# An expert layer on TensorE: tokens as the stationary operand, the activation turned back by four transposes

## The chip, the cores and the metric

One Trainium2 chip, one of its cores. The metric is the device time of one execution, in microseconds (us). Everything is computed in 32-bit floats, the routing masks apart. Engines are called TensorE (PE in the rows; PEld is its loading of the stationary operand), VectorE (DVE), ScalarE (ACT), GpSimd (POOL) and SyncE (SP, which here only issues DMAs).

## The reference

The input is (64, 2, 4096). A convolution and a projection make 64 x 128 tokens of 256 features. Then comes a selective state-space block with a residual, and then a mixture of experts with a residual. Only the last concerns this change:

```python
h = _L0_tok_ref(x, ...)                              # (64, 128, 256)
h = h + _L0_attn_ref(_layernorm(h), ...)             # state-space block
h = h + _L0_ffn_ref(_layernorm(h), w_gate, wi, wg, wo)

def _L0_ffn_ref(x, w_gate, wi, wg, wo):              # 8 experts, the best 2 of them for each token
    gates = softmax(einsum('btc,ce->bte', x, w_gate))
    ...                                              # combine = the gates of the best two, else 0
    for e in range(E):
        up = x_flat @ wi[e]                          # 256 -> 512
        gate = x_flat @ wg[e]                        # 256 -> 512
        y = silu(gate) * up @ wo[e]                  # 512 -> 256
        out = out + combine_flat[:, e:e + 1] * y
```

## The kernel before

The first two thirds of the time are the convolution, the state-space block and the router, in 16 groups of 512 tokens. During them each token's normalised row is written to DRAM twice, into the region of each of its two experts (`expert_rows`, with the token's number and its gate value as two more columns). The change touches none of that.

The last third is the expert layer. The rows are read back in tiles of 128 tokens that all belong to one expert; there are at most NT = 135 such tiles, and the program always runs 135. All weights of the 8 experts lie in SBUF (`arena`, seen as `w_moe`: per expert 2 x 512 columns of gate weights, 2 x 512 of up weights, 4 x 256 of down weights). A table `tab` in SBUF gives each tile its expert and its first row; an engine that needs the expert reads it into a register (`value_load`, TENSOR_LOAD in the order of instructions).

For tile t the five engines do this, each in its own order and tied by semaphores:

- SyncE loads the 128 rows (`load_tile`, four buffers `xg`, named `delta` in the rows).
- TensorE turns the rows, two transposes of 128x128 (`turn_tile`, L1699), so that features lie on partitions. ScalarE copies the result to SBUF (`evac_x`, L1026).
- TensorE makes the gate product and the up product (`hidden`, L1705). The stationary operand is a 128x128 block of weights, the moving one the turned tokens, 128 columns. With 4 blocks of hidden features and 2 of input features that is 8 matmuls for gate and 8 for up, and hidden features come out on partitions.
- The stationary operand needs a fixed address here, so VectorE first copies the expert's gate weights and up weights (128x1024 each) into the buffers `gate_w` and `up_w` (`copy_weights`, L1395 and L1399; `yz` and `u` in the rows). TensorE waits for them by `gate_copied` and `up_copied`.
- ScalarE applies silu to the gate product (`silu`, L1032); VectorE multiplies it by the up product (`gated`, L1408), which gives `act`, part of `z` in the rows.
- TensorE multiplies `act`, as it lies, by the down weights, 4 matmuls of 256 columns (`down`, L1718), so that tokens come out on partitions. ScalarE scales by the gate value (`weigh`, L1040).
- GpSimd adds the 128 rows onto the output in DRAM by an indirect DMA (`add_tile`, L668), each after the one before has landed (`added`).

TensorE's order in the stage is: turn tile t+1, gate of t, up of t, down of t-1. The loop body holds four tiles; one tile's piece is repeated four times with other buffers. The buffers `pg`, `pu`, `py`, `xgt`, `sg`, `act` exist twice. Bank 7 of PSUM is free in this stage.

A matmul of 32-bit floats appears in the trace as two loads and two matmul records, a transpose as one of each: 8 matmuls are "x16", 4 of them "x8", 2 transposes "x2".

Of the kernel before, what the change touches and what calls it, by code (L numbers as in the profile page):

```python
# [13 lines left out]
P = 128  # L14
# [3 lines left out]
def audio_tower(nc, x, W_embed, b_embed, W_proj, b_proj, W_in, conv_w, conv_b, W_xproj, w_dt, b_dt, A_log,  # L18
                D_param, W_out, w_gate, wi, wg, wo, out):
    B, CI, L = x.shape  # L20
    CM, _, KW = W_embed.shape
    PAD = KW // 2
    T = W_proj.shape[0]
# [6 lines left out]
    NK = C // P  # L30
# [3 lines left out]
    E = w_gate.shape[1]  # L34
    H = wi.shape[2]
    NH = H // P
# [9 lines left out]
    NT = (2 * TOKENS - E) // P + E  # L46
# [13 lines left out]
    with ExitStack() as ctx:  # L60
        def sb(name, shape, dt=F32):
            return ctx.enter_context(nc.sbuf_tensor(name, shape, dt))

        def sem(name):
            return ctx.enter_context(nc.semaphore(name))
# [4 lines left out]
        ident = sb("ident", [P, P])  # L70
# [29 lines left out]
        w_moe = arena[:, :].rearrange("p (e m) -> p e m", e=E)  # L100
# [3 lines left out]
        u = sb("u", [P, NCH, GT])  # L104
        z = sb("z", [P, NCH, GT])
        yz = sb("yz", [P, NCH, GT])
# [50 lines left out]
        tab = sb("tab", [1, 2, NT + 4], I32)  # L157
        pad_at = sb("pad_at", [1, E], I32)
        pad_row = sb("pad_row", [P, ROW])
        XB = 4  # L160
        xg = [flat(delta[:, :, :])[:, i * ROW:(i + 1) * ROW] for i in range(XB)]
        xgt = [xnt[:, i, 0:C] for i in range(2)]
        sg = [xn2t[:, i, :] for i in range(2)]
        act = [z[:, 2 + i, :] for i in range(2)]
        gate_w = [yz[:, 2 * i:2 * i + 2, :].rearrange("p c t -> p (c t)") for i in range(2)]
        up_w = [u[:, 2 * i:2 * i + 2, :].rearrange("p c t -> p (c t)") for i in range(2)]
        yt = [hres[:, i, :] for i in range(2)]
        tok_id = [sb(f"tok_id{i}", [P, 1], U32) for i in range(XB)]
        tok_w = [sb(f"tok_w{i}", [P, 1]) for i in range(XB)]
# [1 line left out]
        psum = ctx.enter_context(nc.psum_tensor("psum", [P, 8, 512], F32))  # L171
# [24 lines left out]
        pg = [psum[:, 0, :], psum[:, 1, :]]  # L196
        pu = [psum[:, 2, :], psum[:, 3, :]]
        py = [psum[:, 4, 0:C], psum[:, 5, 0:C]]
        px = psum[:, 6, :]

        s_emb = sem("s_emb")
        s_par = sem("s_par")
# [84 lines left out]
        w_loaded = sem("w_loaded")  # L287
# [6 lines left out]
        gate_full = sem("gate_full")  # L294
        up_full = sem("up_full")
        silu_ready = sem("silu_ready")
        act_ready = sem("act_ready")
        gate_copied = sem("gate_copied")
        up_copied = sem("up_copied")
        y_full = sem("y_full")  # L300
        y_ready = sem("y_ready")
        added = sem("added")
# [757 lines left out]
        def _(dve):  # L1060
# [285 lines left out]
            base = ROUTER * G  # L1346
# [36 lines left out]
            def meta(i, k):  # L1383
                dve.wait_ge(tile_loaded[k], (16 * (i // XB + 1)) if isinstance(i, int) else (i - k) * (16 // XB) + 16)
                if not (isinstance(i, int) and i < XB):
                    dve.wait_ge(added, 16 * (i - XB + 1))
                nc.vector.tensor_copy(tok_id[k][:, :], xg[k][:, C:C + 1].bitcast(U32))
                nc.vector.tensor_copy(tok_w[k][:, :], xg[k][:, C + 1:C + 2]).then_inc(meta_ready, 1)

            def copy_weights(i, k):  # L1390

                e = dve.value_load(tab[0:1, 0, bass.ds(i, 1)], min_val=0, max_val=E - 1)
                if not (isinstance(i, int) and i < 2):
                    dve.wait_ge(gate_full, i - 1)
                nc.vector.tensor_copy(gate_w[k % 2], w_moe[:, bass.ds(e, 1), 0:NK * H].rearrange("p a h -> p (a h)"))\  # L1395
                    .then_inc(gate_copied, 1)
                if not (isinstance(i, int) and i < 2):
                    dve.wait_ge(up_full, i - 1)
                nc.vector.tensor_copy(up_w[k % 2],  # L1399
                                      w_moe[:, bass.ds(e, 1), NK * H:2 * NK * H].rearrange("p a h -> p (a h)"))\  # L1400
                    .then_inc(up_copied, 1)

            def gated(i, k):
                dve.wait_ge(silu_ready, i + 1)
                dve.wait_ge(up_full, i + 1)
                if not (isinstance(i, int) and i < 2):
                    dve.wait_ge(y_full, i - 1)
                nc.vector.tensor_tensor(act[k % 2], pu[k % 2], sg[k % 2], ALU.mult).then_inc(act_ready, 1)  # L1408

            def tiles(i, last):  # L1410
                number = 3 if last else XB
                for k in range(number):
                    if not (last and k == number - 1):
                        copy_weights(i + k + 1, (k + 1) % XB)
                    meta(i + k, k)
                    gated(i + k, k)

            dve.wait_ge(w_loaded, 16 * 3 * E)
            copy_weights(0, 0)
            tiles(0, False)  # L1420
            with dve.Fori(XB, NT - 3, XB) as i:
                tiles(i, False)
            tiles(NT - 3, True)

        @block.tensor
        def _(pe):
# [4 lines left out]
            for j in range(NJ):  # L1431
                last = nc.tensor.transpose(bank_a[:, j * T:(j + 1) * T], wp_sb[:, j * P:(j + 1) * P], ident[:, :])
# [261 lines left out]
            def turn_tile(i, k):  # L1694
                pe.wait_ge(tile_loaded[k], (16 * (i // XB + 1)) if isinstance(i, int) else (i - k) * (16 // XB) + 16)
                if not (isinstance(i, int) and i < 1):
                    pe.wait_ge(xgt_ready, i)
                for q in range(NK):
                    last = nc.tensor.transpose(px[:, q * P:(q + 1) * P], xg[k][:, q * P:(q + 1) * P], ident[:, :])  # L1699
                last.then_inc(xg_turned, 1)  # L1700

            def hidden(i, k, w, dst, done):
                for j in range(NH):
                    for q in range(NK):
                        last = nc.tensor.matmul(dst[k % 2][:, j * P:(j + 1) * P],  # L1705
                                                w[k % 2][:, q * H + j * P:q * H + (j + 1) * P],
                                                xgt[k % 2][:, q * P:(q + 1) * P],
                                                start=(q == 0), stop=(q == NK - 1))
                last.then_inc(done, 1)

            def down(i, k, e):
                pe.wait_ge(act_ready, i + 1)
                if not (isinstance(i, int) and i < 2):
                    pe.wait_ge(y_ready, i - 1)
                for q in range(NH):
                    w = w_moe[:, bass.ds(e, 1), 2 * NK * H + q * C:2 * NK * H + (q + 1) * C]\
                        .rearrange("p a h -> p (a h)")
                    last = nc.tensor.matmul(py[k % 2], act[k % 2][:, q * P:(q + 1) * P], w,  # L1718
                                            start=(q == 0), stop=(q == NH - 1))
                last.then_inc(y_full, 1)  # L1720

            def expert(i):
                return pe.value_load(tab[0:1, 0, bass.ds(i, 1)], min_val=0, max_val=E - 1)

            def tiles(i, first, last):
                number = 3 if last else XB
                for k in range(number):
                    t = i + k
                    e = None if first and k == 0 else expert(t - 1)
                    if not (last and k == number - 1):  # L1730
                        turn_tile(t + 1, (k + 1) % XB)
                    pe.wait_ge(xgt_ready, t + 1)
                    pe.wait_ge(gate_copied, t + 1)
                    if not (isinstance(t, int) and t < 2):
                        pe.wait_ge(silu_ready, t - 1)
                    hidden(t, k, gate_w, pg, gate_full)

                    pe.wait_ge(up_copied, t + 1)
                    if not (isinstance(t, int) and t < 2):
                        pe.wait_ge(act_ready, t - 1)  # L1740
                    hidden(t, k, up_w, pu, up_full)
                    if not (first and k == 0):
                        down(t - 1, (k - 1) % XB, e)

            turn_tile(0, 0)
            tiles(0, True, False)
            with pe.Fori(XB, NT - 3, XB) as i:
                tiles(i, False, False)
            tiles(NT - 3, False, True)
            down(NT - 1, 2, expert(NT - 1))  # L1750
    return nc

# [24 lines left out]
```

## Time and profile before

| | |
|---|---|
| median of 3 runs | 2680.39 us (2678.02 to 2681.0) |
| the profiled execution | 2680.39 us, its span 2678.6 us |
| TensorE busy | 2491.4 us (93% of the span) |
| VectorE busy | 2042.0 us (76%) |
| GpSimd busy | 1944.1 us (73%) |
| ScalarE busy | 1465.2 us (55%) |

The shares of busy time are averages over two different stages. Up to about 1920 us VectorE and GpSimd are as full as TensorE; after it VectorE is busy for about three tenths of the time and TensorE without a break. The end of a matmul record is modelled and reaches beyond the start of the next, so the cost of a chain of matmuls is read from where it starts to where the next chain starts, not from its busy time. In the timeline a row that stands for several records gives the start of the first and the time until the modelled end of the last.

### The profile page before, as it was taken

What the parts mean: (1) busy time and instruction counts of PE and PEld (TensorE: products, weight loads), DVE (VectorE), ACT (ScalarE), POOL (GpSimd) and SP (SyncE); (2) the same over time, 40 slices, a digit from 0 to 9 for tenths busy, and PEclk for the clock granted to TensorE, in tenths of its full rate; (3) what the DMA queues carried; (4) which work ended last, traced back from release to release, by engine and by line L of the source; (5) the groups of instructions that cost most, each with busy time, mean ns of one, the idle gap of its engine ahead of it and who ended that gap; (6) DMA issues with size and microseconds to landing.
All of it is one profiled execution on the core that took longest, in us unless ns stands there. A gap on an engine that the chain in (4) does not pass through costs nothing. (4 is left out here: it accounts for less than half of the span.)

```text
span 2678.6 us, 35269 instructions
## 1 busy us (share of the span) xinstructions
PE 2491.4 (93%) x10676; PEld 1523.5 (57%) x10677; DVE 2042.0 (76%) x2163; ACT 1465.2 (55%) x2940; POOL 1944.1 (73%) x944
## 2 busy tenths in 40 slices
PE   4799999999999999999999999987499999999998
PEld 2234444444444444444444444433499999999998
DVE  0599999999999999999999999999333333333333
ACT  2676767767677676776767767764122222222222
POOL 1598999999999999999999999998322222222222
PEclk9899999999999999999999999998699999999999
DMA  1321414224142241422414224131622223222322
GB/s 43 143 95 63 151 39 151 104 74 152 41 150 106 71 152 42 151 104 71 152 42 152 104 69 151 41 142 65 203 47 47 47 47 48 47 47 46 47 46 33
DMA packets 125319, 236.06 MB, mean 88 GB/s; under 512 B 46289, under 2 KB 93426, under 8 KB 108834
## 3 DMA queue, kind: packets, MB, share of 16 engines
q1 hardware_dynamic: 98198, 200.42, 22.1%
q0 software_dynamic: 25984, 34.36, 7.5%
q8 instruction: 44, 0.72, 0.1%
q14 instruction: 57, 0.47, 0.1%
q10 hardware_dynamic: 1036, 0.09, 0.0%
HBM read 182.09 MB, written 53.65 MB: 88 GB/s over the span
## 5 line engine op out<-in xcount | busy, mean ns | idle before, releaser
L564 POOL TENSOR_TENSOR arena<-u,arena 128x2048 f32<-128x2048 f32 x255 | 1156.0, 4534 | 29.4 <-DVE psum L1108 24.7
L1108 DVE TENSOR_TENSOR_SCAN psum<-psum,arena 128x1024 f32<-128x1024 f32 x416 | 950.9, 2286 | 76.0 <-ACT psum L861 73.3
L1548 PE MATMUL psum<-hc,ident 128*128 128x512 f32 x1664 | 812.1, 611 | 65.0 <-DVE hc L1142 64.8
L861 ACT ACTIVATE psum<-delta,a_neg 128x508 f32<-128x508 f32 x1024 | 654.7, 671 | 0.0
L668 POOL DMA_INDIRECT out_dram<-hres,tok_id x135 | 210.2, 1557 | 548.2 <-ACT hres L1040 500.8
L1548 PEld LDWEIGHTS psum<-hc,ident 128*128 128x128 f32 x1664 | 307.3, 194 | 458.2 <-issue 326.9
L1142 DVE TENSOR_TENSOR hc<-psum,arena 128x1024 f32<-128x1024 f32 x416 | 507.6, 1220 | 9.1
L1408 DVE TENSOR_TENSOR z<-psum,xn 128x512 f32<-128x512 f32 x135 | 93.3, 691 | 432.7 <-issue 320.7
L855 ACT ACTIVATE psum<-zeros 128x8 f32<-128x8 f32 x512 | 89.5, 175 | 367.2 <-DVE hc L1142 329.5
L1040 ACT ACTIVATE hres<-psum,tok_w 128x256 f32<-128x256 f32 x135 | 64.1, 475 | 400.4 <-PE psum L1718 385.5
L1501 PE MATMUL psum<-xi,diag_cw 128*128 128x512 f32 x512 | 253.8, 620 | 31.3 <-ACT xi L752 31.3
L1705 PE MATMUL psum<-xnt,yz 128*128 128x128 f32 x2160 | 264.9, 276 | 0.0
L1705 PE MATMUL psum<-xnt,u 128*128 128x128 f32 x2160 | 263.9, 275 | 0.0
L1718 PE MATMUL psum<-arena,z 128*128 x1080 | 255.3, 379 | 0.0
L1470 PE MATMUL psum<-xnt,w_in_sb 128*128 128x512 f32 x512 | 246.2, 604 | 8.8 <-ACT z L836 6.2
L1705 PEld LDWEIGHTS psum<-xnt,yz 128*128 128x128 f32 x2160 | 253.6, 193 | 0.1
L1705 PEld LDWEIGHTS psum<-xnt,u 128*128 128x128 f32 x2160 | 252.8, 192 | 0.0
L1718 PEld LDWEIGHTS psum<-arena,z 128*128 128x128 f32 x1080 | 195.0, 190 | 20.9
L1501 PEld LDWEIGHTS psum<-xi,diag_cw 128*128 128x128 f32 x512 | 97.3, 192 | 162.2 <-issue 113.9
L1470 PEld LDWEIGHTS psum<-xnt,w_in_sb 128*128 128x128 f32 x512 | 98.1, 193 | 136.9 <-issue 118.2
L1032 ACT ACTIVATE xn<-psum 128x512 f32<-128x512 f32 x135 | 80.6, 597 | 161.6 <-PE psum L1705 161.6
L596 POOL DMA_INDIRECT expert_rows<-row,slot x120 | 120.2, 1002 | 36.9 <-issue 30.0
(199 smaller groups left out, 2760.8 us busy)
## 6 DMA issues: line engine op xcount, KB each, us to landing
arena<-ssm_rows SPq DMA_DIRECT2D x128, 1024.0 KB, 5.8
delta<-expert_rows SPq DMA_DIRECT2D x135, 129.0 KB, 2.0
h_saved_rows<-hnew SPq DMA_DIRECT2D x16, 512.0 KB, 6.8
hres<-h_saved_rows SPq DMA_DIRECT2D x16, 512.0 KB, 3.5
out_dram<-h SPq DMA_DIRECT2D x16, 512.0 KB, 2.9
draw<-ssm_rows SPq DMA_DIRECT2D x16, 256.0 KB, 3.3
arena<-in_L_ffn_wg_dram SPq DMA_DIRECT2D x8, 512.0 KB, 9.9
arena<-in_L_ffn_wi_dram SPq DMA_DIRECT2D x8, 512.0 KB, 10.4
```

The lines of the kernel that those rows point to most:

```text
L564: pool.tensor_tensor(dBx[k % 2], rep, b_rep[:, q * QN:(q + 1) * QN, :], ALU.mult).then_inc(dbx_ready, 1)
L596: pool.indirect_dma_start(out=rows_dram[:, :], out_offset=bass.IndirectOffsetOnAxis(ap=slot[:, k, b:b + 1], axis=0), in_=row[:, b, :], in_ ...
L668: pool.indirect_dma_start(out=out.rearrange("b o l -> (b o) l"), out_offset=bass.IndirectOffsetOnAxis(ap=tok_id[k][:, 0:1], axis=0), in_=y ...
L861: last = nc.scalar.activation(o, d, ACT.Exp, scale=a_neg[:, c, n:n + 1])
L1108: nc.vector.tensor_tensor_scan(out_, h, src, 0.0, ALU.mult, ALU.add).then_inc(scan_done, 1)
L1142: nc.vector.tensor_tensor(flat(hc[n % 2][:, :, :]), flat(dA[k % 2]), flat(c_rep[:, 2 * j:2 * j + 2, :]), ALU.mult).then_inc(hc_ready, 1)
L1408: nc.vector.tensor_tensor(act[k % 2], pu[k % 2], sg[k % 2], ALU.mult).then_inc(act_ready, 1)
L1470: last = nc.tensor.matmul(dst, w_in_sb[:, k, c * P:(c + 1) * P], xnt[:, k, :], start=(k == 0), stop=(k == NK - 1))
L1501: last = nc.tensor.matmul(dst, diag_cw[:, c, k, :], xi[c % 2][:, :, k:k + T], start=(k == 0), stop=(k == TAPS - 1))
L1548: last = nc.tensor.matmul(yacc[c % 2], ident[:, :], state[:, i, :], start=False, stop=(nth_sum[k] == LAST_SUM[c] and i == 1))
L1705: last = nc.tensor.matmul(dst[k % 2][:, j * P:(j + 1) * P], w[k % 2][:, q * H + j * P:q * H + (j + 1) * P], xgt[k % 2][:, q * P:(q + 1) * ...
L1718: last = nc.tensor.matmul(py[k % 2], act[k % 2][:, q * P:(q + 1) * P], w, start=(q == 0), stop=(q == NH - 1))
```

## The change

Gate and up products are made the other way round: the turned tokens are the stationary operand (two blocks of 128x128), the weights the moving one, 512 columns a time, read in place from `w_moe` by the expert's register. The copies into `gate_w` and `up_w` go. The product now comes out with tokens on partitions, and so `act` does too. The down product needs it with hidden features on partitions, so TensorE turns `act` by four transposes into bank 7 (`turn_act`) and VectorE copies the bank into the new buffers `actt` (`evac_at`). TensorE's new order is: turn tile t+1, gate of t, turn `act` of t-1, up of t, down of t-1.

```diff
-            def copy_weights(i, k):
-
-                e = dve.value_load(tab[0:1, 0, bass.ds(i, 1)], min_val=0, max_val=E - 1)
...
-                nc.vector.tensor_copy(gate_w[k % 2], w_moe[:, bass.ds(e, 1), 0:NK * H].rearrange("p a h -> p (a h)"))\
-                    .then_inc(gate_copied, 1)
...
-                    .then_inc(up_copied, 1)
...
+            def evac_at(i, k):
+                dve.wait_ge(at_full, i + 1)
+                if not (isinstance(i, int) and i < 2):
                     dve.wait_ge(y_full, i - 1)
...
+                nc.vector.tensor_copy(actt[k % 2], pt).then_inc(actt_ready, 1)
...
                 for k in range(number):
...
+                    if not (first and k == 0):
+                        evac_at(i + k - 1, (k - 1) % XB)
                     meta(i + k, k)
                     gated(i + k, k)
...
-            def hidden(i, k, w, dst, done):
-                for j in range(NH):
-                    for q in range(NK):
-                        last = nc.tensor.matmul(dst[k % 2][:, j * P:(j + 1) * P],
-                                                w[k % 2][:, q * H + j * P:q * H + (j + 1) * P],
-                                                xgt[k % 2][:, q * P:(q + 1) * P],
-                                                start=(q == 0), stop=(q == NK - 1))
+            def hidden(i, k, e, base, dst, done):
+                for q in range(NK):
+                    w = w_moe[:, bass.ds(e, 1), base + q * H:base + (q + 1) * H].rearrange("p a h -> p (a h)")
+                    last = nc.tensor.matmul(dst[k % 2], xgt[k % 2][:, q * P:(q + 1) * P], w,
+                                            start=(q == 0), stop=(q == NK - 1))
                 last.then_inc(done, 1)
 
+            def turn_act(i, k):
+                pe.wait_ge(act_ready, i + 1)
+                if not (isinstance(i, int) and i < 1):
+                    pe.wait_ge(actt_ready, i)
+                for q in range(NH):
+                    last = nc.tensor.transpose(pt[:, q * P:(q + 1) * P], act[k % 2][:, q * P:(q + 1) * P], ident[:, :])
+                last.then_inc(at_full, 1)
+
             def down(i, k, e):
-                pe.wait_ge(act_ready, i + 1)
+                pe.wait_ge(actt_ready, i + 1)
...
-                    last = nc.tensor.matmul(py[k % 2], act[k % 2][:, q * P:(q + 1) * P], w,
+                    last = nc.tensor.matmul(py[k % 2], actt[k % 2][:, q * P:(q + 1) * P], w,
...
                 for k in range(number):
                     t = i + k
-                    e = None if first and k == 0 else expert(t - 1)
+                    e_before = expert(t - 1) if k == 0 and not first else e if k else None
+                    e = expert(t)
                     if not (last and k == number - 1):
                         turn_tile(t + 1, (k + 1) % XB)
                     pe.wait_ge(xgt_ready, t + 1)
-                    pe.wait_ge(gate_copied, t + 1)
                     if not (isinstance(t, int) and t < 2):
                         pe.wait_ge(silu_ready, t - 1)
-                    hidden(t, k, gate_w, pg, gate_full)
-
-                    pe.wait_ge(up_copied, t + 1)
-                    if not (isinstance(t, int) and t < 2):
-                        pe.wait_ge(act_ready, t - 1)
-                    hidden(t, k, up_w, pu, up_full)
+                    hidden(t, k, e, 0, pg, gate_full)
                     if not (first and k == 0):
-                        down(t - 1, (k - 1) % XB, e)
+                        turn_act(t - 1, (k - 1) % XB)
+
+                    hidden(t, k, e, NK * H, pu, up_full)
+                    if not (first and k == 0):
+                        down(t - 1, (k - 1) % XB, e_before)
```

The order of instructions on TensorE within the loop, second tile, from the gate product to the first matmul of the down product. Before (`yz` and `u` are the copied weights, `xnt` the turned tokens, `arena` the weights in place, `z` the activation; an ISA row computes an address):

```order
L1705 MATMUL psum<-xnt,yz 128x128 [waits silu_ready,gate_copied,xgt_ready]
L1705 MATMUL psum<-xnt,yz 128x128 x7
L1705 MATMUL psum<-xnt,u 128x128 [waits act_ready,up_copied]
L1705 MATMUL psum<-xnt,u 128x128 x7
L1718 ISA [waits y_ready,act_ready]
L1718 MATMUL psum<-arena,z 128x256
```

And now, at the same place (L1696 is `hidden`, L1705 now `turn_act`, L1715 `down`):

```order
L1696 ISA [waits silu_ready,xgt_ready]
L1696 MATMUL psum<-arena,xnt 128x512
L1696 ISA
L1696 MATMUL psum<-arena,xnt 128x512
L1705 MATMUL psum<-ident,z 128x128 [waits actt_ready,act_ready]
L1705 MATMUL psum<-ident,z 128x128 x3
L1696 ISA
L1696 MATMUL psum<-arena,xnt 128x512
L1696 ISA
L1696 MATMUL psum<-arena,xnt 128x512
L1715 ISA [waits y_ready,actt_ready]
L1715 MATMUL psum<-arena,z 128x256
```

Sixteen matmuls of 128 columns became four of 512, four transposes stand between gate and up, and the waits for the copies are gone.

At the head of the loop on TensorE, where the body starts anew, before:

```order
L1747 UNCONDITIONAL_BRANCH
L1747 ISA
L1723 TENSOR_LOAD tab
L1723 ISA x2
L1695 ISA
L1697 REGISTER_ALU [waits tile_loaded1]
L1699 MATMUL psum<-ident,delta 128x128 [waits xgt_ready]
```

and now:

```order
L1744 UNCONDITIONAL_BRANCH
L1744 ISA
L1720 TENSOR_LOAD tab
L1720 ISA x3
L1720 TENSOR_LOAD tab
L1720 ISA x2
L1686 REGISTER_ALU
L1688 REGISTER_ALU [waits tile_loaded1]
L1690 MATMUL psum<-ident,delta 128x128 [waits xgt_ready]
```

The first tile of the body now loads two experts from the table instead of one; the other three still load one each.

On VectorE, one tile of the loop before (`tok_id` and `tok_w` are the token numbers and gate values taken from the loaded rows, `xn` the silu):

```order
L1392 TENSOR_LOAD tab
L1392 ISA x2
L1395 ISA [waits gate_full]
L1395 COPY yz<-arena 128x1024
L1399 ISA [waits up_full]
L1399 COPY u<-arena 128x1024
L1386 REGISTER_ALU [waits tile_loaded2]
L1387 COPY tok_id<-delta 128x1 [waits added]
L1388 COPY tok_w<-delta 128x1
L1408 TENSOR_TENSOR z<-psum,xn 128x512 [waits y_full,up_full,silu_ready]
```

and now:

```order
L1400 COPY z<-psum 128x512 [waits y_full,at_full]
L1385 REGISTER_ALU [waits tile_loaded2]
L1386 COPY tok_id<-delta 128x1 [waits added]
L1387 COPY tok_w<-delta 128x1
L1390 REGISTER_ALU
L1394 TENSOR_TENSOR z<-psum,xn 128x512 [waits at_full,up_full,silu_ready]
```

Two copies of weights and a table load are gone from each tile; one copy of the turned activation stands at its start.

## Rows read from the trace of the kernel before

**Rows 1.** The page, part 2: busy tenths and granted TensorE clock in 40 slices.
```profile
PE   4799999999999999999999999987499999999998
...
DVE  0599999999999999999999999999333333333333
...
PEclk9899999999999999999999999998699999999999
```

**Rows 2.** The page, part 4: the chain that ended last, shares by engine.
```profile
PE 28%; DMA 0%; POOL 0%; issue 0%; POOLq 0%; ACT 0%; SPq 0%
```

**Rows 3.** Busy by stretch: us, PE, PEld, DVE, ACT, POOL (records), TensorE clock, DMA.
```profile
1865.70:1875.90 10.20, 10.20 (x57) 5.92 (x56) 9.89 (x10) 1.73 (x5) 1.90 (x1) 1.00 0.74 249
...
1935.00:2660.00 725.00, 725.00 (x5517) 691.45 (x5516) 277.54 (x659) 177.49 (x395) 203.97 (x131) 1.00 0.29 47
```

**Rows 4.** Timeline of TensorE, one tile: start, us, operation, shapes, records.
```profile
2001.81 0.38 PE L1699 MATMUL psum<-ident,delta 128*128 128x128 f32 x2
2002.03 1.95 PE L1705 MATMUL psum<-xnt,yz 128*128 128x128 f32 x16
2003.82 1.95 PE L1705 MATMUL psum<-xnt,u 128*128 128x128 f32 x16
2005.60 1.89 PE L1718 MATMUL psum<-arena,z 128*128 x8
2007.33 0.38 PE L1699 MATMUL psum<-ident,delta 128*128 128x128 f32 x2
```

**Rows 5.** Groups, TensorE, 1922 to 2679 us: busy, mean ns | idle before.
```profile
L1705 PE MATMUL psum<-xnt,yz 128*128 128x128 f32 x2160 | 264.9, 276 | 0.0
L1718 PE MATMUL psum<-arena,z 128*128 x1080 | 255.3, 379 | 0.0
```

**Rows 6.** Timeline of TensorE with matmuls of 512 and of 8 columns.
```profile
1403.40 1.85 PE L1597 MATMUL psum<-w_gate_sb,xn 128*128 128x8 f32 x16
1405.11 0.61 PE L1449 MATMUL psum<-ident,xw 128*45 128x128 f32 x4
...
1865.75 1.88 PE L1548 MATMUL psum<-hc,ident 128*128 128x512 f32 x4
1867.46 1.88 PE L1548 MATMUL psum<-xn,ident 128*128 128x512 f32 x4
```

**Rows 7.** Timeline of TensorE with four transposes of 128x128.
```profile
1839.80 0.60 PE L1589 MATMUL psum<-ident,row 128*128 128x128 f32 x4
1840.24 1.88 PE L1548 MATMUL psum<-hnew,ident 128*128 128x512 f32 x4
```

**Rows 8.** Timeline of VectorE over two tiles, the second crossing the loop's head.
```profile
2005.86 0.69 DVE L1408 TENSOR_TENSOR z<-psum,xn 128x512 f32<-128x512 f32 x1 [3.25 <-issue]
2006.72 0.69 DVE L1395 COPY yz<-arena 128x1024 f32 x1 [0.17 <-issue]
...
2011.38 0.69 DVE L1408 TENSOR_TENSOR z<-psum,xn 128x512 f32<-128x512 f32 x1 [3.24 <-issue]
2012.52 0.69 DVE L1395 COPY yz<-arena 128x1024 f32 x1 [0.45 <-issue]
```

**Rows 9.** Timeline where TensorE waits for VectorE's mask.
```profile
1903.20 0.19 DVE L1190 TENSOR_TENSOR oh<-psum,kmax 128x32 bf16<-128x32 f32 x1
...
1903.53 0.25 PE L1609 MATMUL psum<-oh,below 128*128 128x8 bf16 x4 [2.88 <-DVE oh L1190]
```

**Rows 10.** Timeline of the last tiles.
```profile
2667.88 3.62 PE L1718 MATMUL psum<-arena,z 128*128 x16
2669.81 0.47 ACT L1040 ACTIVATE hres<-psum,tok_w 128x256 f32<-128x256 f32 x1 [2.92 <-PE psum L1718]
2671.17 1.55 POOL L668 DMA_INDIRECT out_dram<-hres,tok_id  x1 [3.74 <-ACT hres L1040]
2671.54 0.47 ACT L1040 ACTIVATE hres<-psum,tok_w 128x256 f32<-128x256 f32 x1 [1.25 <-PE psum L1718]
2674.73 1.56 POOL L668 DMA_INDIRECT out_dram<-hres,tok_id  x1 [2.00 <-DMA out_dram<-hres,tok_id]
```

More of the change, by code:

```diff
@@ L164, in audio_tower @@
         act = [z[:, 2 + i, :] for i in range(2)]
-        gate_w = [yz[:, 2 * i:2 * i + 2, :].rearrange("p c t -> p (c t)") for i in range(2)]
-        up_w = [u[:, 2 * i:2 * i + 2, :].rearrange("p c t -> p (c t)") for i in range(2)]
+        actt = [z[:, i, :] for i in range(2)]
         yt = [hres[:, i, :] for i in range(2)]
@@ L198, in audio_tower @@
         py = [psum[:, 4, 0:C], psum[:, 5, 0:C]]
-        px = psum[:, 6, :]
+        px, pt = psum[:, 6, :], psum[:, 7, :]
         s_emb = sem("s_emb")
@@ L297, in audio_tower @@
         act_ready = sem("act_ready")
-        gate_copied = sem("gate_copied")
-        up_copied = sem("up_copied")
+        at_full = sem("at_full")
+        actt_ready = sem("actt_ready")
         y_full = sem("y_full")
@@ L1388, in meta @@
                 nc.vector.tensor_copy(tok_w[k][:, :], xg[k][:, C + 1:C + 2]).then_inc(meta_ready, 1)
-            def copy_weights(i, k):
-                e = dve.value_load(tab[0:1, 0, bass.ds(i, 1)], min_val=0, max_val=E - 1)
-                if not (isinstance(i, int) and i < 2):
-                    dve.wait_ge(gate_full, i - 1)
-                nc.vector.tensor_copy(gate_w[k % 2], w_moe[:, bass.ds(e, 1), 0:NK * H].rearrange("p a h -> p (a h)"))\
-                    .then_inc(gate_copied, 1)
[L1397 to L1400, printed above, removed]
-                    .then_inc(up_copied, 1)
             def gated(i, k):
@@ L1406, in gated, with tiles @@
                 if not (isinstance(i, int) and i < 2):
+                    dve.wait_ge(at_full, i - 1)
+                nc.vector.tensor_tensor(act[k % 2], pu[k % 2], sg[k % 2], ALU.mult).then_inc(act_ready, 1)
+            def evac_at(i, k):
+                dve.wait_ge(at_full, i + 1)
+                if not (isinstance(i, int) and i < 2):
                     dve.wait_ge(y_full, i - 1)
-                nc.vector.tensor_tensor(act[k % 2], pu[k % 2], sg[k % 2], ALU.mult).then_inc(act_ready, 1)
-            def tiles(i, last):
+                nc.vector.tensor_copy(actt[k % 2], pt).then_inc(actt_ready, 1)
+            def tiles(i, first, last):
                 number = 3 if last else XB
                 for k in range(number):
-                    if not (last and k == number - 1):
-                        copy_weights(i + k + 1, (k + 1) % XB)
+                    if not (first and k == 0):
+                        evac_at(i + k - 1, (k - 1) % XB)
                     meta(i + k, k)
                     gated(i + k, k)
-            dve.wait_ge(w_loaded, 16 * 3 * E)
-            copy_weights(0, 0)
-            tiles(0, False)
+            tiles(0, True, False)
             with dve.Fori(XB, NT - 3, XB) as i:
-                tiles(i, False)
-            tiles(NT - 3, True)
+                tiles(i, False, False)
+            tiles(NT - 3, False, True)
+            evac_at(NT - 1, 2)
         @block.tensor
@@ L1726, in tiles @@
                 number = 3 if last else XB
+                e = None
                 for k in range(number):
                     t = i + k
-                    e = None if first and k == 0 else expert(t - 1)
+                    e_before = expert(t - 1) if k == 0 and not first else e if k else None
+                    e = expert(t)
                     if not (last and k == number - 1):
@@ L1749, in _ @@
             tiles(NT - 3, False, True)
+            turn_act(NT - 1, 2)
             down(NT - 1, 2, expert(NT - 1))
```

## The prediction, made before the changed kernel ran

> **What bounds the kernel now.** I first read the busy tenths by slice. The change touches the expert layer alone, which is the stretch where VectorE's row falls from 9 to 3 while TensorE's stays at 9 [rows 1]. The chain that ended last says the same: TensorE holds 28% of the span, all other engines round to nothing, so from about 1924 us on the end is set by TensorE alone [rows 2]. The busy times by stretch sharpen it. From 1935 to 2660 us TensorE is busy for 725.00 of 725.00 us at a granted clock of 1.00, the 2.4 GHz level, and VectorE for 277.54 [rows 3]. So in this stage nothing waits in front of TensorE, and the removed copies were hidden: they cost the kernel nothing, and taking them away gives nothing. Only TensorE's own work per tile counts, and any new hole in it.
>
> The timeline of one tile gives that work, read from start to start [rows 4]. Turning takes 2002.03 - 2001.81 = 0.22 us, gate 1.79, up 1.78, down 1.73. That is 5.52 us, from 2001.81 to 2007.33, and the next tile follows without a hole. The groups confirm that the pattern holds through the stage: 2160 records for gate are 135 tiles of 16, 1080 for down are 135 of 8, with no idle time before either [rows 5].
>
> **What the change does to TensorE's work.** Gate and up shrink from 32 records of 128 columns to 8 of 512. The columns that stream through are the same, 4096 either way, so the only gain is in what a record costs beside its columns. Before, a record takes 3.57 / 32 = 0.112 us. Four records of 512 columns, each with a load of its own, run from 1865.75 to 1867.46, 1.71 us, 0.428 each [rows 6], in a stretch whose clock is 1.00 too [rows 3]. Eight take 3.42 us. The gain is 3.57 - 3.42 = 0.15 us per tile, times 135 = 20 us.
>
> What is added is `turn_act`, four transposes of 128x128. The same form with the same number stands in the router, from 1839.80 to 1840.24: 0.44 us, 0.11 each, and it is followed directly by records of 512 columns, as it will be here [rows 7]. The two transposes of a tile give the same price (0.22 for two [rows 4]). This is on the path: TensorE is one engine with no idle time into which it could go. 0.44 x 134 = 59 us; the 135th, at the very end, is counted below. Down keeps its shapes and its 1.73 us.
>
> The new tile is 0.22 + 1.71 + 0.44 + 1.71 + 1.73 = 5.81 us against 5.52, which is 0.29 more. Unrounded per stage: 59.0 - 19.7 = +39.3 us.
>
> Here a rule of the Trainium skill speaks against this sum. "TensorE: Matmul & The Clock Gate", section "Back-to-back issue gap", says that in a stream of load and matmul pairs both set the spacing, and puts 128 columns at about 81 ns and 512 columns at only about 131 ns. By that ratio the eight wide records would take 8 x 0.112 x 131 / 81 = 1.45 us, and the kernel would come out near 2680.4 - (2.12 - 0.44) x 135 = 2454 us, an estimate from the page's figures. The part of the rule that both operations count is visible here, the ratio is not: the row at 512 columns has 0.428 us.
>
> **What the edits at no cost depend on.** The new round trip is TensorE turning `act` of t-1, VectorE copying it, TensorE starting down of t-1; up of t, 1.71 us, lies between. VectorE starts 0.26 us after the producing chain has handed over (TensorE's down starts at 2005.60, VectorE's multiplication, which waited for up, at 2005.86 [rows 4, 8]). The copy reads 128x512 from PSUM, and the nearest row, the multiplication of the same size out of PSUM, takes 0.69 us [rows 8]. Between VectorE's end and TensorE's start there were 1903.53 - 1903.39 = 0.14 us in the case of a small mask [rows 9]; with the load of a 32-bit block ahead of it I take 0.25. The sum is 0.26 + 0.69 + 0.25 = 1.20 us, under 1.71, so down finds its operand with 0.5 us to spare. If the cover went, the price would be whatever exceeds 1.71; at twice my estimate 0.7 us per tile, 94 us, but each part has a row and I see no way to double it. VectorE itself has room: it loses two copies of 0.69 and gains one, and what queues behind its new wait, the two small copies and the multiplication, is needed only after up, and the turn of that product comes 1.73 + 0.22 + 1.71 = 3.7 us later.
>
> `turn_act` waits for `act_ready` of t-1. That product is finished about 0.26 + 0.69 = 0.95 us after up of t-1 ends, and down of t-2, the turning and gate of t stand before it, 3.66 us. Covered. ScalarE keeps its work and its order, and still finds gate finished before up.
>
> At the head of the loop TensorE now makes two table loads in place of one, before it can issue the next turning. The trace of TensorE doesn't show these, VectorE's bounds them: between the start of its multiplication and its next copy lie 2006.72 - 2005.86 = 0.86 us, in which it loads one expert, and 2012.52 - 2011.38 = 1.14 us where the loop branches too [rows 8]. A load is then at most 0.86 us and the branch adds 0.28. Two and the branch are at most 2.0 us. The cover is what TensorE has in its queue when it gets there: down is released at about 1.20 us into up's 1.71, so 0.5 + 1.73 = 2.2 us less the time to issue down's instructions, which I put at 0.5, leaves 1.7. From below the cost is nothing (the loads overlap the queue, as the single one does before), from above 0.3 us per round of four tiles, 33 rounds, 10 us. I take nothing, because before the change the head of the loop left no trace at all in the tile period. "DMA: Bandwidth & Descriptors", section "Latency and other measured facts", has a floor of about 600 ns for a table load of this kind; by it two and the branch would be about 1.5 us, an estimate, and would fit under the cover. No row shows one alone.
>
> The last tile has no cover. After down of 133 (ends 2667.88 + 1.73 = 2669.61) come the turn, 0.44, and the round trip, 1.20, so down of 134 starts 1.64 us late. The last ScalarE pass then ends at 2671.54 + 0.47 + 1.64 = 2673.65, and GpSimd, which needed 0.89 us from such an end to its start (2670.28 to 2671.17), could start at 2674.54. It started at 2674.73 before, held by the previous output DMA [rows 10]. So this late start is hidden, by 0.2 us. The first tile runs partly at the lower clock in both kernels, with the same columns; it loses the wait for nothing, since weights were copied ahead. I count zero.
>
> **The sum.** The profiled execution took 2680.39 us with a span of 2678.6, and 2680.39 is also the median of the runs. 2680.4 + 59.0 - 19.7 = 2719.7, say 2720 us, 1.5% slower. A measurement of this kernel can tell about 0.2%, 5.4 us, from no change.
>
> **Rivals.**
> - *TensorE gets new holes* (the loop's head, or down waiting for `actt_ready`). For it: a table load more, and a round trip with half a microsecond to spare where the old kernel had none in it. Against: the rows that bound it. 0.15 us per tile would add 20 us: about 2740. Chance 0.12.
> - *Loads of the stationary operand set the pace, so wide records are cheap* (the other side: not slower). For it: 16 records of only 8 columns take 1403.40 to 1405.11 = 1.71 us, 0.107 each, nearly the price of 128 columns [rows 6]; so at 128 columns a record is as much load as columns, and 32 loads become 8. If a load and its columns added up, 256 columns at 1.73 / 8 = 0.216 [rows 4] would put a column at (0.216 - 0.107) / 248 = 0.00044 us, and 512 columns at 0.33. Gate and up would be 2.63 us, a saving of 0.94 less 0.44, times 134 = 67 us: about 2613. It decides as soon as a wide record is under (3.57 - 0.44) / 8 = 0.391 us. Against: the wide rows show 0.428, four times 0.107, so a load is hidden behind its neighbour's columns and not added. Chance 0.03.
> - *The transposes are nearly free*, slipped between wide records while the loads idle. Then the gain of 20 us stands alone: 2661. Against: a transpose occupies the same array as a matmul, and after wide records the four in the router cost their full 0.44. Chance 0.01.
> - *The forecast*, TensorE unbroken at about 5.81 us per tile: 0.84, with its own range 2713 to 2727 (0.428 or 0.431 per record is 3 us; the loop's head up to 10).
>
> The likeliest gives 2720. The range 2711 to 2738 leaves out the cheap-record and free-transpose cases and part of the holes. Slower by over 0.2%: 0.95; faster 0.03; the rest, some mixture that ends within 0.2%, 0.02.
>
> **What would show it.** Right: TensorE busy without idle from about 1935 us to the end, tile period 5.81 us, four wide records in 1.71, four transposes in 0.44, VectorE about two tenths busy, no wait of down on VectorE. Wrong: a row of idle TensorE before down or before the turning of every fourth tile; wide records away from 0.428 when they stream from the expert weights by register; or a stage before 1920 us whose time has changed, where I expect none. What would overturn the sign is a tile period under 5.52 us.

## The result and the profile after

| | before | changed |
|---|---|---|
| median | 2679.28 us (4 runs, 2678.02 to 2681.0) | 2723.1 us (4 runs, 2720.97 to 2724.24) |
| ratio | | 1.0168, 95% interval 1.0154 to 1.018 |
| profiled span | 2678.6 us | 2724.9 us |

The forecast was 2720 us with a range of 2711 to 2738; the kernel became slower by 44 us, where 39 were forecast. The ratio is taken over all eleven runs of the changed kernel that are on record (2720.97 to 2726.97 us, median 2724.35), by which it is 45 us. The spans of the two profiled executions are 46.3 us apart. The page of the changed kernel (span, then busy time, share and instructions, then busy tenths and granted clock in slices):

```profile
span 2724.9 us, 29896 instructions
...
PE 2535.1 (93%) x7976; PEld 1294.5 (48%) x7977; DVE 1960.3 (72%) x2027; ACT 1465.4 (54%) x2940; POOL 1943.0 (71%) x944
...
PE   4899999999999999999999999976799999999999
...
DVE  0599999999999999999999999996222222222222
...
PEclk9899999999999999999999999998899999999999
...
PE psum L1696 17%; PE psum L1715 8%; PE psum L1705 2%; PE psum L1690 1%; POOL expert_rows L642 0%; DMA out_dram<-hres,tok_id 0%; DMA expert_rows<-row,slot 0%; DMA delta<-expert_rows 0%; POOLq L60 0%; ACT hres L1039 0%; SPq L469 0%; ACT xnt L1025 0%; POOLq L666 0%; SPq L470 0%; POOLq L667 0%
```

VectorE fell from three tenths to two in the expert layer, and TensorE makes 2700 fewer records, yet TensorE's busy time rose by 44 us and it still holds the chain that ended last: gate and up (L1696) 17%, down (L1715) 8%, the new turning (L1705) 2%. Weight loading lost 229 us of busy time (1523.5 before, 1294.5 now), and the kernel is slower all the same. Busy time by stretch, in the order of columns of [rows 3]:

```profile
1935.00:2700.00 765.00, 764.74 (x2868) 467.73 (x2867) 195.50 (x520) 176.22 (x392) 202.41 (x130) 1.00 0.28 44
```

TensorE has no idle time to speak of, at the same clock of 1.00. What it waits for from 1922 us to the end is a list of four rows (us in all, times, longest):

```profile
PE psum L1690 <- DMA delta<-expert_rows: 17.4, 1, 17.4
PE psum L1715 <- DVE z L1400: 0.9, 1, 0.9
PE psum L1690 <- ACT xnt L1025: 0.6, 1, 0.6
PE psum L1690 <- issue: 0.3, 1, 0.3
```

The first and the third lie at the very start of the stage, the second before the last down. Where the end of the stage lies is therefore a matter of the tile's own length, which the timeline of TensorE gives, from one head of the loop (the turning at 2017.33) to past the next (2040.81):

```profile
2017.33 0.43 PE L1690 MATMUL psum<-ident,delta 128*128 128x128 f32 x2
...
2023.27 0.38 PE L1690 MATMUL psum<-ident,delta 128*128 128x128 f32 x2
...
2034.91 0.38 PE L1690 MATMUL psum<-ident,delta 128*128 128x128 f32 x2
2035.12 1.88 PE L1696 MATMUL psum<-arena,xnt 128*128 x4
2036.84 0.60 PE L1705 MATMUL psum<-ident,z 128*128 128x128 f32 x4
2037.28 1.88 PE L1696 MATMUL psum<-arena,xnt 128*128 x4
2039.00 1.89 PE L1715 MATMUL psum<-arena,z 128*128 x8
2040.81 0.43 PE L1690 MATMUL psum<-ident,delta 128*128 128x128 f32 x2
2041.08 1.96 PE L1696 MATMUL psum<-arena,xnt 128*128 x4
2042.88 0.60 PE L1705 MATMUL psum<-ident,z 128*128 128x128 f32 x4
...
2046.76 0.38 PE L1690 MATMUL psum<-ident,delta 128*128 128x128 f32 x2
```

Read from start to start, as in [rows 4]. Between 2023.27 and 2034.91 lie two tiles of 5.82 us: 0.22 for turning the rows, 1.72 gate, 0.44 turning `act`, 1.72 up, 1.73 down. Around the loop's head it is different. Down takes 1.81 instead of 1.73 (2039.00 to 2040.81), the turning 0.27 instead of 0.22, the gate 1.80 instead of 1.72, 0.21 us in all. The periods on both sides of the head are 5.90 and 5.95. Of all 132 periods from 1929.47 us on, 70 are 5.82. The other 62 come as 31 pairs of 5.88 to 5.96, two periods of every four, one pair for each time that the loop branches back; one of them is 6.24, with 0.26 us of idle time on "issue", and why that round alone is so long stays open. The pairs add 0.21 us per round, 6.6 us in all. Before the change every period was 5.52 or 5.53, the head of the loop included. So the 46.3 us are 39.6 of longer work (132 x 0.30), 6.6 of a hole that comes back once per round, and 0.1 before and behind these periods. What lies before the expert layer did not change: its first turning starts at 1922.02 us, where it was 1922.50.

The modelled ends of the records hide the hole: the idle time in front of those records is nearly all zero in the views, and only the starts show it.

The loading of the stationary operand says that instructions come late there. Two rows of its timeline, the first of a usual turning, the second at the head:

```profile
2005.36 0.36 PEld L1690 LDWEIGHTS psum<-ident,delta 128*128 128x128 f32 x2
...
2040.80 0.20 PEld L1690 LDWEIGHTS psum<-ident,delta 128*128 128x128 f32 x2 [0.32 <-issue]
```

Usually the first load of the turning starts 0.21 us ahead of its matmul (2005.36 against 2005.57) and follows the one before it at once; at the head it had been idle 0.32 us, waiting for nothing the profile shows ("issue"), and started 0.01 us ahead of the matmul.

### The profile page after: what moved, and what is told of

Read it like the earlier page. It is cut to its first block and busy times, and to the rows that moved or that the text cites. A ratio compares the mean times of both kernels' runs of the same rounds, so it can differ in the third digit from the quotient of the medians.

```text
span 2724.9 us, 29896 instructions
## 1 busy us (share of the span) xinstructions
PE 2535.1 (93%) x7976; PEld 1294.5 (48%) x7977; DVE 1960.3 (72%) x2027; ACT 1465.4 (54%) x2940; POOL 1943.0 (71%) x944
## 5 line engine op out<-in xcount | busy, mean ns | idle before, releaser
L1696 PE MATMUL psum<-arena,xnt 128*128 x1080 | 512.3, 597 | 0.0
L1400 DVE COPY z<-psum 128x512 f32<-128x512 f32 x135 | 93.4, 692 | 455.1 <-PE psum L1705 455.1
L1715 PE MATMUL psum<-arena,z 128*128 x1080 | 255.2, 379 | 0.9 <-DVE z L1400 0.9
L1696 PEld LDWEIGHTS psum<-arena,xnt 128*128 128x128 f32 x1080 | 185.1, 191 | 132.2 <-issue 131.0
L1715 PEld LDWEIGHTS psum<-arena,z 128*128 128x128 f32 x1080 | 205.1, 190 | 86.2 <-issue 65.2
L540 POOL TENSOR_TENSOR delta<-delta,soft 128x512 f32<-128x512 f32 x64 | 81.5, 1274 | 52.2 <-ACT delta L829 52.2
```

The source lines that it names most:

```text
L1400: nc.vector.tensor_copy(actt[k % 2], pt).then_inc(actt_ready, 1)
L1696: last = nc.tensor.matmul(dst[k % 2], xgt[k % 2][:, q * P:(q + 1) * P], w, start=(q == 0), stop=(q == NK - 1))
L1715: last = nc.tensor.matmul(py[k % 2], actt[k % 2][:, q * P:(q + 1) * P], w, start=(q == 0), stop=(q == NH - 1))
```

## The experiments

Each row is a median; "before" ran beside the experiments (2680.92 us median in each of the two groups). The interval is that of the ratio, and the ratio of "changed" is to the 2679.28 us above.

| run | what | us | ratio to before, 95% interval | tile period |
|---|---|---|---|---|
| changed | | 2723.1 | 1.0168 (1.0154 to 1.018) | 5.82, and 5.88 to 5.96 (once 6.24) |
| e1 | one table load moved behind gate | 2717.69 | 1.0139 (1.0122 to 1.0156) | 5.82 |
| e2 | before, two loads at the head | 2681.44 | 1.0 (0.999 to 1.0009) | 5.52 |
| e3 | wide records alone | 2661.33 | 0.9928 (0.9911 to 0.9944) | 5.38 |
| e4 | transposes alone | 2737.25 | 1.0214 (1.0197 to 1.0231) | 5.96 |
| e5 | two loads in every tile | 2726.27 | 1.0173 (1.0156 to 1.019) | 5.82, and 5.89 to 5.95 (once 6.29) |
| e6 | `act` turned after up | 2901.72 | 1.0824 (1.0806 to 1.0843) | 6.95, and 7.08 to 7.67 |
| e7 | before, no copies | 2679.83 | 0.9995 (0.9985 to 1.0004) | 5.52 |

### e3 and e4: the two terms of the sum, each alone

e3 makes the products the new way but leaves out turning `act` and VectorE's copy of it; down reads it as it lies, so the result is another, and is released early, by `act_ready`.

```diff
-                    if not (first and k == 0):
-                        turn_act(t - 1, (k - 1) % XB)
-
+                    if not (isinstance(t, int) and t < 2):
+                        pe.wait_ge(act_ready, t - 1)
                     hidden(t, k, e, NK * H, pu, up_full)
...
-                    last = nc.tensor.matmul(py[k % 2], actt[k % 2][:, q * P:(q + 1) * P], w,
+                    last = nc.tensor.matmul(py[k % 2], act[k % 2][:, q * P:(q + 1) * P], w,
```

> The changed kernel without the four transposes and without VectorE's copy of them: down takes the product as it lies, so its result is another; all sizes are kept. It measures the gain of wide records alone. Forecast's step: 135 x 0.15 = 20 us less than before, 2659 to 2660 us, period 5.37. If the hole at the loop's head stays with two loads: 2666. Rival (loads of the stationary operand set the pace): 2545 to 2600 us.

e4 is the kernel before with turning and copy added, and their result unused.

```diff
                     hidden(t, k, gate_w, pg, gate_full)
+                    if not (first and k == 0):
+                        turn_act(t - 1, (k - 1) % XB)
                     pe.wait_ge(up_copied, t + 1)
```

> The kernel before, with the four transposes of the product and VectorE's copy of them added, whose result is not used; down still takes the product as it lies and waits for no copy. It measures the transposes alone. Forecast's step: 134 x 0.44 = 59 us more, 2738 us, period 5.96, and no new idle time, VectorE having room for a third copy of 0.69 us. Rival (transposes partly hidden): under 2720 us.

Measured: 2661.33 and 2737.25 us. The timelines of TensorE, e3:

```profile
2042.74 0.38 PE L1687 MATMUL psum<-ident,delta 128*128 128x128 f32 x2
2042.96 3.60 PE L1693 MATMUL psum<-arena,xnt 128*128 x8
2046.40 1.89 PE L1712 MATMUL psum<-arena,z 128*128 x8
2048.12 0.38 PE L1687 MATMUL psum<-ident,delta 128*128 128x128 f32 x2
...
2053.50 0.38 PE L1687 MATMUL psum<-ident,delta 128*128 128x128 f32 x2
```

and e4:

```profile
2042.79 1.95 PE L1715 MATMUL psum<-xnt,yz 128*128 128x128 f32 x16
2044.58 0.60 PE L1726 MATMUL psum<-ident,z 128*128 128x128 f32 x4
2045.01 1.95 PE L1715 MATMUL psum<-xnt,u 128*128 128x128 f32 x16
```

In e3 eight wide records take 2046.40 - 2042.96 = 3.44 us, 0.430 each, and the period is 5.38: 0.14 us less than before, times 135 is 19 us, against 20 forecast and 19.6 measured. In e4 the four transposes take 0.43 to 0.44 us, and the period is 0.44 longer: 59 us forecast, 56 measured (its interval reaches from 53 to 62). The two add up to the changed kernel's 5.82. The rival in which loads set the pace would have shown 0.33 us or less per wide record in e3 and is gone, and so is the one with free transposes: in e4 they cost 0.44 us among records of 128 columns, and in the changed kernel, where that rival had them slip between wide records, 2037.28 - 2036.84 = 0.44 as well. The ratio of the Trainium skill ("TensorE: Matmul & The Clock Gate", "Back-to-back issue gap") asked for 0.112 x 131 / 81 = 0.18 us here, an estimate; this kernel's 32-bit records have 0.430, and the measurement decides.

### e7: what the removed copies had cost

```diff
-                    if not (last and k == number - 1):
-                        copy_weights(i + k + 1, (k + 1) % XB)
...
-                    pe.wait_ge(gate_copied, t + 1)
...
-                    pe.wait_ge(up_copied, t + 1)
```

(`gate_w` and `up_w` name the weights of experts 0 and 1 in place, the same two for all tiles, so the result is another.)

> The kernel before without VectorE's copies of weights: the stationary operand is read in place from the first two experts for all tiles, so the result is another; sizes and order are kept. It measures what the removed copies cost. Forecast's step (hidden, worth nothing): 2679 us, period 5.52. Rival (their traffic or waits slow TensorE's own reads): up to 10 us less.

Measured: 2679.83 us, no change within 0.15%. VectorE's busy time in a stretch of the stage, by the columns of [rows 3]:

```profile
1935.00:2650.00 715.00, 715.00 (x5445) 682.02 (x5444) 104.89 (x387) 175.26 (x390) 201.74 (x130) 1.00 0.30 47
```

VectorE is busy for 104.89 of 715 us, where it had 277.54 of 725 [rows 3], and TensorE for 715.00 of 715.00 as before. The tile period is 5.52 us with the copies and without them. The copies were free, their waits and their traffic included. That a stationary operand needs a fixed address is the reason given for them above; no run tests it.

### e1, e2, e5: where the hole at the loop's head comes from

e1 moves the second table load behind gate.

```diff
-                    e_before = expert(t - 1) if k == 0 and not first else e if k else None
+                    e_before = e
                     e = expert(t)
...
                     hidden(t, k, e, 0, pg, gate_full)
+                    if k == 0 and not first:
+                        e_before = expert(t - 1)
```

> The changed kernel, but at the head of the loop the expert of tile t-1 is loaded after the gate product instead of ahead of the turning. In the changed kernel the tile period is 5.82 us, but in two of every four tiles 5.88 to 5.96, 0.22 us per round of the loop, 7 us in all, starting at the loop's head. Theory A (the second table load at the head comes too late to be covered): the long periods go or shrink to well under half, about 2716 us. Rival B (the branch back and what is fetched after it, with one load or two): they stay at 0.2 us per round, 2723 us.

e2 gives the kernel before the second load, unused.

```diff
                     e = None if first and k == 0 else expert(t - 1)
+                    if k == 0 and not first:
+                        expert(t)
```

> The kernel before, with a second, unused load of an expert at the head of the loop, as the changed kernel has it. Theory A1 (two loads alone make the hole): +7 us, about 2686, with long periods at the loop's head. Theory A2 (two loads hurt only because down is released late in the changed kernel, by VectorE's copy, so that little work is queued behind it): no change, 2679 us, every period 5.52.

e5 makes two loads in every tile of the changed kernel.

```diff
-                    e_before = expert(t - 1) if k == 0 and not first else e if k else None
+                    e_before = None if first and k == 0 else expert(t - 1)
```

> The changed kernel, but every tile of the loop makes two table loads ahead of its turning, not only the first, where the loop also branches back. Theory A (two loads use up what TensorE has queued, branch or no branch): holes of about 0.1 to 0.2 us in every tile, 15 to 25 us more than the changed kernel, 2738 to 2748. Theory C (two loads just fit, and only with the branch on top do they not): the long periods stay at two in four, 2723 us.

Measured: 2717.69, 2681.44 and 2726.27 us. The times of e1 and e5 lie within some microseconds of the changed kernel's. The four runs of e1 (2716.33 to 2719.02 us) all lie below its eleven, but those of e5 overlap them, so the periods of the timeline must carry the verdict. They are clear. In e1 all 132 periods are 5.82, those at the head included. TensorE in e1:

```profile
2036.87 0.38 PE L1690 MATMUL psum<-ident,delta 128*128 128x128 f32 x2
...
2042.69 0.38 PE L1690 MATMUL psum<-ident,delta 128*128 128x128 f32 x2
...
2048.51 0.38 PE L1690 MATMUL psum<-ident,delta 128*128 128x128 f32 x2
...
2054.33 0.38 PE L1690 MATMUL psum<-ident,delta 128*128 128x128 f32 x2
...
2060.15 0.38 PE L1690 MATMUL psum<-ident,delta 128*128 128x128 f32 x2
```

The last of these periods is the one across the loop's head. One load and the branch leave no hole, so the branch alone is not the cause (rival B). In e2 all periods are 5.52 or 5.53: two loads and the branch leave none either, where down is released early. Across the head of e2:

```profile
2028.49 0.38 PE L1699 MATMUL psum<-ident,delta 128*128 128x128 f32 x2
...
2034.01 0.38 PE L1699 MATMUL psum<-ident,delta 128*128 128x128 f32 x2
```

e3 says the same, and it is nearer to the changed kernel: it has the wide records, the two loads and the branch, and differs at the head only in that nothing is turned and down is released early. All its 132 periods are 5.38, the head's own too (2048.12 to 2053.50 above); the 2666 us that its expectation had for a hole that stays did not come. In e5 the three tiles inside the body make two loads and keep 5.82; only around the head it is 5.89 to 5.95 as in the changed kernel. I had expected more holes by theory A, and theory A in that form falls. The changed kernel itself agrees: it makes two loads also where the loop is entered and behind its last round, without branching back, and both periods are 5.82. So the hole needs the second load (e1), the branch back (e5) and a late release of down (e2 and e3; neither changes the release alone, so that it is the release rests also on the lengths worked out under e6). TensorE in e5, head at 2038.44 and the next three tiles:

```profile
2038.44 0.43 PE L1690 MATMUL psum<-ident,delta 128*128 128x128 f32 x2
...
2044.39 0.38 PE L1690 MATMUL psum<-ident,delta 128*128 128x128 f32 x2
...
2050.21 0.38 PE L1690 MATMUL psum<-ident,delta 128*128 128x128 f32 x2
...
2056.03 0.38 PE L1690 MATMUL psum<-ident,delta 128*128 128x128 f32 x2
```

### e6: the round trip without its cover

```diff
-                    if not (first and k == 0):
-                        turn_act(t - 1, (k - 1) % XB)
-
+                    if not (isinstance(t, int) and t < 2):
+                        pe.wait_ge(act_ready, t - 1)
                     hidden(t, k, e, NK * H, pu, up_full)
                     if not (first and k == 0):
+                        turn_act(t - 1, (k - 1) % XB)
                         down(t - 1, (k - 1) % XB, e_before)
```

> The changed kernel with the four transposes moved from between gate and up to after up, directly ahead of down, so that nothing lies over the round trip TensorE, VectorE, TensorE. It measures that round trip, which the forecast put at 0.26 + 0.69 + 0.25 = 1.20 us. Forecast's step: the period is 5.82 + 1.20 = 7.0 us, TensorE idle before every down, 161 us more than the 2716 of a kernel without the hole at the loop's head: about 2877 us. If the round trip is only VectorE's 0.69 plus little, 0.9 us: 2837. The hole at the loop's head needs a full queue to show and may go or grow.

Measured: 2901.72 us. TensorE and VectorE, first at the head of the loop (the tile that begins at 2036.67), then within it:

```profile
2032.66 0.60 PE L1705 MATMUL psum<-ident,z 128*128 128x128 f32 x4
2033.29 0.69 DVE L1400 COPY z<-psum 128x512 f32<-128x512 f32 x1 [5.54 <-PE psum L1705]
2034.13 1.99 PE L1715 MATMUL psum<-arena,z 128*128 x8 [0.87 <-DVE z L1400]
2036.67 0.43 PE L1690 MATMUL psum<-ident,delta 128*128 128x128 f32 x2 [0.55 <-issue]
...
2054.53 0.60 PE L1705 MATMUL psum<-ident,z 128*128 128x128 f32 x4
2055.16 0.69 DVE L1400 COPY z<-psum 128x512 f32<-128x512 f32 x1 [5.54 <-PE psum L1705]
2056.00 1.99 PE L1715 MATMUL psum<-arena,z 128*128 x8 [0.87 <-DVE z L1400]
2057.82 0.38 PE L1690 MATMUL psum<-ident,delta 128*128 128x128 f32 x2
```

Inside the loop the transposes would hand over at 2054.53 + 0.44 = 2054.97. VectorE starts 0.19 later, takes 0.69, and down starts 0.15 after its end: 1.03 us, against 1.20 forecast. Down then takes 1.82 instead of 1.73, and none of its loads ran ahead of it; so the period grows by 1.13, to 6.95. At the head the turning starts 2036.67 - 2034.13 = 2.54 us after down, 2.69 after VectorE's end at 2033.98. That second number I take as the length of what TensorE's instruction stream does between the release of down and the next turning: issue down, branch back, load two table entries. The row has the turning wait 0.55 us on "issue", for no other engine. In the changed kernel VectorE ends at 2038.17 before the same head, and the turning starts at 2040.81, 2.64 later:

```profile
2037.48 0.69 DVE L1400 COPY z<-psum 128x512 f32<-128x512 f32 x1 [3.35 <-PE psum L1705]
```

So the stream needs about 2.65 us there, and TensorE has work for 2.56 (up until 2039.00, down until 2040.73). It misses by 0.1, and the turning and the gate behind it, whose first loads could not run ahead, take another 0.13 (0.05 and 0.08).

e6 also gives the stream without the branch back, where the loop is entered:

```profile
1947.15 0.69 DVE L1400 COPY z<-psum 128x512 f32<-128x512 f32 x1 [5.54 <-PE psum L1705]
...
1950.20 0.43 PE L1690 MATMUL psum<-ident,delta 128*128 128x128 f32 x2 [0.23 <-issue]
```

VectorE ends at 1947.84, and two loads and the issue of down take until 1950.20, 2.36 us (2.21 behind the last round). That is less than 2.56, so in the changed kernel it is covered, and with 0.3 to 0.5 more for the branch back (2.69 less 2.36 or 2.21) it is not: this is why e5 shows no hole inside the body.

Uncovered, as here, the head costs 0.7 and 0.3 in two periods of each of the 31 rounds, and the entry and the end of the loop another 1.1 together. The sum is 134 x 1.13 + 31 x 1.0 + 1.1 = 184 us over the 2717.7 of a kernel without the hole (e1), 2901, and 2901.7 was measured; the 2877 that I expected left the head out.

## Why the prediction was right, and where it missed

- **TensorE alone bounds the stage, and the copies cost nothing**: shown by e7 (2679.83 us) and by the list of waits of the changed kernel, in which TensorE waits 17.4 and 0.6 us for its first rows, 0.9 for the last `actt`, and between them for nothing but 0.3 once.
- **Wide records give back 0.15 us per tile**: 0.14 in e3, 19 us instead of 20 (a record took 0.430 us, not 0.428).
- **The transposes cost 0.44 us per tile, nothing of it hidden**: shown by e4.
- **The round trip fits under up**: it is 1.03 us instead of 1.20 (e6), and in the changed kernel down waits for VectorE only once, at the very end.
- **The last tile's late start is hidden**: from the second last down to the last output DMA were 2674.73 - 2667.88 = 6.85 us [rows 10]. After it is 2721.00 - 2714.14 = 6.86, although the last down started 2717.36 - 2715.87 = 1.49 us later than it could have without the new trip (1.64 in the forecast):

```profile
2714.14 1.89 PE L1715 MATMUL psum<-arena,z 128*128 x8
...
2715.87 0.60 PE L1705 MATMUL psum<-ident,z 128*128 128x128 f32 x4
...
2717.36 1.99 PE L1715 MATMUL psum<-arena,z 128*128 x8 [0.88 <-DVE z L1400]
...
2721.00 1.56 POOL L667 DMA_INDIRECT out_dram<-hres,tok_id  x1 [2.01 <-DMA out_dram<-hres,tok_id]
```

- **The step that missed is the head of the loop.** It was priced from nothing to 10 us and I took nothing, because the head had left no trace in the old period. It cost 6.6 us (0.21 x 31), nearly all that the spans differ from the sum. So a part of the rival "new holes" came true, at a third of its 0.15 us per tile. Its sign would have been missed: "a row of idle TensorE before the turning of every fourth tile" shows once, and the hole stands only in the start times. My upper bound had been close: two loads and the branch at most 2.0, and 0.5 for issuing down, 2.5 together, and 2.64 with 0.14 for the handover, against 2.65 measured. The cover was larger than I had it (2.56 us from the release, not 2.2), and the slower turning and gate behind the hole (0.13) were no term of mine, so that the 6.6 lies between my bounds is in part luck. The fault was to argue from the old head, where down is released a whole tile earlier: with an early release the same loads and branch cost nothing (e2, e3). The Trainium skill's floor of about 600 ns per table load ("DMA: Bandwidth & Descriptors", "Latency and other measured facts") led to an estimate of 1.5 us for loads and branch, which would have fitted. No run shows a single load by itself: within e6's loop one load and the issue of down fit into 1.82 us (2056.00 to 2057.82), at the head two and the branch take 2.54, so a load and the branch together are at least 0.7, which neither contradicts the floor nor shows it. With 0.5 for issuing down and 0.14 for the handover the estimate comes to 2.1, half a microsecond short of the measured 2.65; whether the loads, the branch or the issue of down is longer than taken stays open.

A kernel that beats both did not come out of this. With the hole closed (e1) the new form has 2717.69 us. The wide records' 0.7% (e3) can be had only if `act` need not be turned on TensorE, and I know of no way to that here.

## What to carry to other kernels

Swapping the stationary and the moving operand of these 32-bit matmuls changed only what a record costs beside its columns (0.006 us for each of the 24 records saved per tile), so every transpose that it made necessary (0.11 us) weighed as much as some twenty saved records. Work removed from an engine that is not waited for is worth nothing, however much it is (two copies of 0.69 us per tile, here). Where a release moves later in an in-order queue, the things behind it that were free before, such as a load of a register or a loop's branch, must be summed anew against what is left in the queue.

## What the runs showed of the hardware that I had not expected

- TensorE can run dry by instruction supply while hardly a view shows it as idle: 0.21 us per round of the loop stand only in the start times (once in 31 rounds 0.26 us show as idle), since modelled ends overlap the next start by 0.16 us.
- Where the first loads of a chain of matmuls did not run ahead, the whole chain took 0.08 to 0.09 us longer: down 1.82 instead of 1.73 (e6), the gate 1.80 instead of 1.72 at the loop's head.
- Two table loads are free inside a tile (e5) and free at the head with an early release (e2, e3). The cost appeared only where about 2.65 us of instruction stream met 2.56 us of queued work.
